# The last chunk of a field-product kernel stored in five transfers, four of them of four rows

## The diff under test

Of the last chunk (two fields, 128 rows) 112 rows go in one DMA and the last 16 rows in four DMAs of four rows each, which run on the first four DMA engines alone. All five count on a semaphore of their own, and SyncE waits for it at the end.

```diff
+FEW = 4
...
+        tail_stored = sem("tail_stored")
...
-                for c, (a, b) in enumerate(chunks):
+                for c, (a, b) in enumerate(chunks[:-1]):
...
-                for c in range(len(chunks) - IN_FLIGHT, len(chunks)):
+
+                a, b = chunks[-1]
+                slot = a % RING
+                sp.wait_ge(filled, pieces_until[b])
+                for lo, hi in [(0, P - 16)] + [(r, r + FEW) for r in range(P - 16, P, FEW)]:
+                    sp.dma_start(out_rows[lo:hi, a * ROW:b * ROW],
+                                 ring[lo:hi, slot * ROW:(slot + b - a) * ROW]).then_inc(tail_stored, 16)
+
+                for c in range(len(chunks) - 1 - IN_FLIGHT, len(chunks) - 1):
                     sp.wait_ge(stored[c % IN_FLIGHT], times_stored(c))
+                sp.wait_ge(tail_stored, 16 * (1 + 16 // FEW))
```

## The computation

```python
proj = jnp.einsum('bfe,feg->bfg', x, bilinear_kernel)
out = proj[:, :, None, :] * x[:, None, :, :]
return out.reshape(B, field_size * field_size, embedding_size)   # 512 x 2500 x 32
```

## The kernel as it stood

| what | value |
|---|---|
| time, median of 3 runs | 394.36 us |
| the profiled execution's own time | 393.61 us |
| its span | 391.8 us |
| VectorE busy | 328.1 us, 84% of the span |
| TensorE matmul busy | 53.7 us, 14% |
| GpSimd busy | 26.2 us, 7% |
| store queue, share of the 16 DMA engines | 99.1% |
| written to HBM | 163.84 MB |
| moved, mean over the span | 427 GB/s |

### Profiler output for the unedited kernel

One profiled execution on the slowest core, in us unless ns is written; L12 is line 12 of the kernel. 1 busy time (PEld: TensorE's weight loads), 2 busy tenths in 40 slices (PEclk: granted clock), 3 DMA queues, 4 the chain that ended last, 5 costly groups with the idle time before them and its releaser, 6 DMA issues.

```text
span 391.8 us, 708 instructions
## 1 busy us (share of the span) xinstructions
PE 53.7 (14%) x174; PEld 35.2 (9%) x174; DVE 328.1 (84%) x67; ACT 17.1 (4%) x60; POOL 26.2 (7%) x14
## 2 busy tenths in 40 slices
PE   5512121221111200111012112021121000000000
PEld 4401010110100100110001001010010000000000
DVE  3999999999999998898989889898988989893000
ACT  2300000000000000000000000000000000000000
POOL 1896000000000000000000000000000000000000
DMA  8999999999989989899898999999999999999996
GB/s 311 410 429 429 450 418 450 470 406 441 470 376 466 460 388 465 388 465 459 388 465 389 465 453 394 465 459 394 459 394 459 459 394 459 394 459 459 394 465 273
DMA packets 6147, 167.36 MB, mean 427 GB/s; under 512 B 2176, under 2 KB 2176, under 8 KB 2816
## 3 DMA queue, kind: packets, MB, share of 16 engines
q1 hardware_dynamic: 5872, 167.29, 99.1%
q10 hardware_dynamic: 272, 0.03, 0.1%
HBM read 3.48 MB, written 163.84 MB: 427 GB/s over the span
## 4 chain that ended last, share of the span: by engine, by line
DMA 47%; DVE 29%; issue 11%; POOL 2%; PE 2%; ACT 0%; SPq 0%; DVEq 0%; POOLq 0%
DMA out_dram<-ring 46%; DVE ring L167 29%; POOL ring L141 2%; PE proj_ps L240 1%; DMA x_sb<-in_r_inputs_dram 1%; PE xT_ps L221 1%; PE xT_ps L224 0%; ACT proj_sb L197 0%; SPq L120 0%; DVEq L162 0%; POOLq L140 0%; SPq L122 0%
## 5 line engine op out<-in xcount | busy, mean ns | idle before, releaser
L167 DVE TENSOR_TENSOR ring<-x_sb,proj_ps 128x6400 f32<-128x6400 f32 (+3 forms) x66 | 327.4, 5023 | 28.0 <-DMA out_dram<-ring 22.7
L246 PE MATMUL proj_ps<-w_sb,xT 128*128 128x128 f32 (+1 forms) x100 | 37.3, 477 | 257.2 <-DVE ring L167 256.1
L246 PEld LDWEIGHTS proj_ps<-w_sb,xT 128*128 128x128 f32 (+1 forms) x100 | 25.2, 313 | 273.8 <-issue 271.1
L141 POOL TENSOR_TENSOR ring<-x_sb,proj_sb 128x1600 f32<-128x1600 f32 x7 | 24.8, 3577 | 8.9 <-ACT proj_sb L197 8.9
L189 ACT COPY xT<-xT_ps 128x128 f32<-128x128 f32 (+1 forms) x50 | 13.2, 265 | 277.2 <-PE xT_ps L224 277.2
L224 PE MATMUL xT_ps<-ident,x_sb 128*128 128x128 f32 (+1 forms) x50 | 21.3, 427 | 0.0
L224 PEld LDWEIGHTS xT_ps<-ident,x_sb 128*128 128x128 f32 (+1 forms) x50 | 11.1, 221 | 0.5
L240 PE MATMUL proj_ps<-w_first,xT_first 32*128 32x32 f32 x16 | 4.0, 400 | 0.0
L240 PEld LDWEIGHTS proj_ps<-w_first,xT_first 32*128 32x128 f32 x16 | 3.6, 320 | 1.0 <-issue 1.0
L221 PE MATMUL xT_ps<-ident,x_sb 128*32 128x128 f32 x8 | 2.0, 410 | 4.4 <-DMA x_sb<-in_r_inputs_dram 4.4
L150 DVE MEMSET w_sb<- 128x800 f32 x1 | 0.7, 725 | 1.0 <-PEq L276 1.0
(11 more groups left out here) (1 smaller groups left out, 0.1 us busy)
## 6 DMA issues: line engine op xcount, KB each, us to landing
out_dram<-ring SPq DMA_DIRECT2D x19, 7200.0 KB, 35.5
out_dram<-ring SPq DMA_DIRECT2D x1, 6400.0 KB, 22.3
out_dram<-ring SPq DMA_DIRECT2D x1, 5600.0 KB, 15.8
out_dram<-ring SPq DMA_DIRECT2D x3, 1600.0 KB, 5.6
out_dram<-ring SPq DMA_DIRECT2D x1, 4000.0 KB, 12.4
x_sb<-in_r_inputs_dram SPq DMA_DIRECT2D x3, 800.0 KB, 7.1
out_dram<-ring SPq DMA_DIRECT2D x1, 2400.0 KB, 7.1
x_sb<-in_r_inputs_dram SPq DMA_DIRECT2D x2, 400.0 KB, 3.8
```

Of the source, the lines that this page charges most:

```text
L141: nc.gpsimd.tensor_tensor(out=ring[:, f * ROW:(f + 1) * ROW].rearrange("p (j e) -> p j e", e=E), in0=x_sb[:, 0:ROW].rearrange("p (j e) -> ...
L167: nc.vector.tensor_tensor(out=ring[:, slot * ROW:(slot + fields) * ROW].rearrange("p (i j e) -> p i j e", i=fields, e=E), in0=x_sb[:, x_co ...
L246: last = nc.tensor.matmul(proj_ps[:, bank:bank + rows], xT[0:rows, (n % 2) * P:(n % 2 + 1) * P], w_sb[0:rows, f * E:f * E + rows], start=T ...
```

## Timing with the edit

Run time stayed within half a per cent, up by 0.36%.

The changed kernel took 395.23 us (median of 7 runs, 394.91 to 395.64) against 393.75 us for the kernel before beside it (7 runs): a ratio of 1.0036, 95% interval 1.0026 to 1.0046, which is 1.48 us slower. The profiled execution took 395.38 us, its span is 393.6 us.

The account below looks back on a forecast made before the run. Bound by stores: twelve engines save 0.48 us, four gain 1.44 us, moving the end from 391.04 to about 390.65 us, with 0.1 us for completions. From 394.36 us it predicted 394.2 us, range 393.5 to 395.8.

Parts of the forecast that it names:

- Bound by the stores, and issue does not matter: Whole kernel: the store queue keeps the DMA engines busy 99.1% of the span; one or five issues changes nothing.
- Twelve engines save a row: Last chunk: twelve engines write seven rows instead of eight, each saving 0.48 us.
- Four gain 1.44 us: Last chunk: the first four engines write four more rows after giving up one, each ending 1.44 us later.
- The completions of the small transfers, 0.1 us: End of the last chunk: small transfers add completions on all engines, estimated at 0.1 us.
- The strongest way to a slower kernel: One of the first four engines is the latest: its end moves to 391.04 + 1.44, the time to 395.8 us.
- Among the eleven early ones: The first four engines are among eleven ending near 389.2 us before the change; they would then end near 390.65 us.
- likeliest case: All four engines end early before the change; the kernel's end moves from 391.04 to about 390.65 us, 0.4 us earlier.
- second case: One of the four is among three engines ending at 389.4 to 389.8 us; the end is up to 0.25 us later.
- The range and chances: Whole kernel: 393.5 to 395.8 us; faster by over 0.2% 0.10, within 0.2% 0.57, slower by over 0.2% 0.33.

## Review

### Why the prediction was wrong

**Main cause.** Each four-row transfer reads four neighbouring SBUF partitions with four engines (it leaves four small packets of completion, the store of 128 rows 16), and the four partitions tested share a way out that carries about what one engine draws. Reading the same four partitions with all four transfers made rows take 1.98 us instead of 0.48 and the kernel 399.13 us; letting each transfer take every fourth row, with rows per engine, transfers and bytes unaltered, took 394.22 us where the change took 395.11 us beside it. So 0.89 us of the 1.51 us loss on that chip is the sharing. The first run of every fourth row, on another chip, took 394.31 us beside 393.59 for the kernel before.

The Trainium skill, "SBUF — State Buffer", section "Door 1: The DMA port swizzle", says that partitions 0 to 3 lie on a single DMA port and gives 27.6 GB/s measured for them. The runs agree for partitions 112 to 115: 25.9 GB/s for four engines together.

**Bound by the stores, and issue does not matter: right.** SyncE took 1.1 to 1.2 us for each four-row issue instead of 0.35 us, but was done with all of them 30 us before the end.

**Twelve engines save a row: right, as far as the latest engine shows it.** With only the 112 rows stored and the last 16 left out the kernel took 393.14 us, 0.45 us under the kernel before, and its last wait fell from 3.8 to 3.3 us.

**"Four gain 1.44 us": the step that failed.** The forecast gave each of the four engines three rows more of 0.48 us, and took a row for 0.48 us wherever it comes from, since every row near the end of the kernel before took that. In that kernel, though, all 16 engines worked through transfers of all 128 partitions, so it could not show what four engines on four neighbouring partitions do. In the changed kernel the first rows of the small transfers took 0.95 us and 1.06 us, and in a second run of it 1.10, 1.18 and 1.42 us. Most later ones took 0.48 us again; that the four engines had fallen out of step by then, so that they no longer read the same group at once, fits this, but was not tested.

**The completions of the small transfers, 0.1 us: not the cause.** The forecast had them on all engines; the trace has 16 small packets more, four for each small transfer. The kernel that takes every fourth row has as many, and the rows of its small transfers, all close to 0.48 us, follow one another.

**The strongest way to a slower kernel: the time came near, the reason was wrong.** It said that one of the first four engines is the latest one, which gives 1.44 us; 1.48 us was measured. But then, with the same four engines at work, every fourth row would have ended four rows after the kernel that stores the 112 rows alone (393.14 us), at 395.06 us or later, and it ended at 394.31 and 394.22. A loss that equals three rows was made of something else.

**"Among the eleven early ones": not borne out, the rest of 0.62 us.** The kernel with every fourth row, its small rows at full rate, is still 0.62 us slower than before. The forecast's likeliest case gave the small transfers to four of the engines that end early: without the row they give up, these are free near 388.7 us. Its second case allowed for one of three slightly late engines, free by about 389.3. With every fourth row the last row starts at about 391.25 us and ends near 391.75; four rows of 0.48 us earlier the engine that ended last began them, at about 389.8, an estimate from the row and its length. That is later than both cases had it. How much of that is an engine that is late anyway, and how much the rows of the 112-row transfer, some of which are stretched (one took 1.01 us where no small transfer follows), is not split: no run took one away without the other.

**The range and chances.** The range of 393.5 to 395.8 held the measured time of 395.23 us, and that was luck in part: it was counted from 394.36 us, and the kernel before beside the change took 393.75. Counted from there it would have ended at 395.2. The likeliest case was wrong: it had the four engines end at about the time of the latest one, 0.4 us earlier than before, and in the changed kernel the last wait was 5.4 us where it had been 3.8.

### What to carry to other kernels

Giving late work to engines that are done early pays only where the extra rows can be read at full rate: look at which partitions the engines read at the same time, not only at how many rows each has. Four neighbouring partitions fed four engines no faster than one, and taking every fourth row got back 0.89 of 1.51 us; one row on each of the 16 engines cost nothing against the kernel before, because its stretched rows ended before the latest engine did. And when a measured loss equals a term of the sum, change that term alone before believing it.

### What the runs showed of the hardware

- Four engines on the same four neighbouring SBUF partitions got 25.9 GB/s in all; each row of 12.8 KB took 1.98 us instead of 0.48.
- Which rows share a transfer moved the time by 0.89 us, with rows per engine, transfers and bytes unchanged.
- A transfer of 112 rows is not read as smoothly as one of 128: stored alone, one of its rows took 1.01 us, where all rows of the kernel before near the end took 0.48.
- A four-row store takes SyncE 1.1 to 1.2 us to issue, one of 112 rows 0.35 us, and one of 16 rows behind it 1.24 us. The Trainium skill, "DMA: Bandwidth & Descriptors", section "Why a DMA increments its semaphore by 16 and not by 1", says that a transfer on fewer than 16 engines leaves the rest of the semaphore's count to the issuing sequencer. The trace agrees in that a four-row store leaves four packets of completion. But this write is not shown to be the longer issue: the store of 16 rows left 16 packets, one for each engine, and took as long to issue. What makes it longer stays open.
